# A gated cross-attention and table-weight FFN kernel: index spreads in three pieces, a reordered prologue, another last tile

## The chip, the cores and the metric

The kernel runs on one core of one Trainium2 chip. Its time is the device time of one execution in microseconds; the median of several is given. The engines are TensorE (PE; PEld is its weight load), VectorE (DVE), ScalarE (ACT), GpSimd (POOL) and SyncE (SP), which here only issues DMA transfers. DMA transfers run on 16 DMA engines; those issued by SP go through one queue (q1), in order.

## The reference

Shapes: x and ctx are (4, 256, 256), so there are 1024 tokens and 1024 keys of width 256; 16 heads of 16.

```python
q = (layernorm(x) @ Wq + bq) / 4 ; k, v = split(ctx @ Wkv + bkv)     # all 1024 tokens see all 1024 keys
q, k = fq_sym(q, per head and token), fq_sym(k, ...)                 # 127 levels
v = fq_sym(v, over the keys)
attn = fq_unsigned(softmax(q k^T))                                   # 255 levels
x = x + tanh(g_xattn) * ((attn @ v) @ Wp + bp)
y = layernorm(x)
W = lut[idx]                      # gate, up: 688 x 256; down: 256 x 688; lut has 16 entries
x = x + tanh(g_ffn) * ((silu(y Wg^T) * (y Wu^T)) Wd^T)
```

## The kernel before, in words

Tokens are cut into 8 tiles of 128. A **unit** u is one head of one tile, u = 16 t + h, 128 units in all. Every engine runs a loop over the units, written out by hand; what else it does beside a unit is placed by numbers such as `RESID`, `NEWTON`, `GU`. For a unit, TensorE computes scores (128 x 1024) into a PSUM buffer `S`, VectorE takes the row's extreme (`max_unit`), ScalarE takes the exponential into 16-bit integers (`exp_unit`), SP transposes a pair of units by DMA (`transpose_probs`), and TensorE multiplies them with v six units later (`times_v`). Probabilities have three pair rooms in the first half of the program's start and six later on. The first unit of a tile needs the tile's query, itself transposed by DMA (`transpose_q`) in the same SP queue.

**Decoding the FFN weights.** The indices (3 matrices) are made 16-bit (`indices_to_16_bits`), written to DRAM (`keep_indices`) as 16 rows, and read back with each row repeated on 8 partitions (`spread_indices`, two column ranges per matrix, six transfers in all). `mark_places` on VectorE compares a piece of them with the number of the partition's group of table entries, TensorE multiplies the marks with `pickers` (`decode_weights`), ScalarE stores, GpSimd adds three parts (`add_parts`). 30 pieces go beside units 1 to 32. The first two spreads are of matrix 0; the others stand in the SP loop at units 3, 7, 11 and 15:

```python
SPREADS = {3: (1, 0), 7: (1, 1), 11: (2, 0), 15: (2, 1)}
```

**The prologue** projects k, v and the first query, quantises k in four blocks (`quantise_keys`, `first_part` on ScalarE, `second_part` on VectorE, `repeat_lower_part` on GpSimd), transposes them by DMA, and then v. On SP the order is `keep_indices(0)`, `spread_indices(0, 0)`, `keep_indices(1)`, `keep_indices(2)`, four key blocks, the first query, `spread_indices(0, 1)`, two blocks of v.

**The end of a tile**: `normalise_o`, transpose, projection, `residual`, layer norm with the inverse root by three Newton steps on GpSimd (`newton`), transpose, gate and up projections (`gate_up`), `store_gate_up` with a tanh on ScalarE, `gate_times_up` on GpSimd, `down`, `result`, `store`. Inside the loop this work stands two tiles behind; for the last two tiles it stands after the loop.

Of the kernel before, what the change touches and what calls it, by code (L numbers as in the profile page):

```python
# [6 lines left out]
def gated_cross_attention_and_lut_ffn(  # L7
# [64 lines left out]
    WARM = 60  # L72
    LAG = 6
    TOUCH = 6

    with ExitStack() as ctx:
# [6 lines left out]
        def sem(name):  # L83
# [46 lines left out]
        parts = [sb(f"parts{i}", [P, 3, PARTS], fp32) for i in range(2)]  # L130
        same_row = sb("same_row", [P, IR], fp32)
# [38 lines left out]
        hT = vT[:, 1, 0:FCH * P]  # L170
        bias_row = vT[0:1, 0, 0:2 * C]
# [30 lines left out]
            yn_ready yT_ready yT_stored  # L202
# [14 lines left out]
        RES, STORE = 1, 2  # L217
        YTR = 1
# [62 lines left out]
        def _(sp):  # L281
# [4 lines left out]
            sp.dma_start(entry[:, :], lut.unsqueeze(0).broadcast_to([IR, VG, VP])).then_inc(s["in_entry"], 16)  # L286
            sp.dma_start(group_sb[:, :], group).then_inc(s["in_entry"], 16)
            sp.dma_start(x_sb[:, 1:NT, :], x.rearrange("(t p) c -> p t c", p=P)[:, 1:NT, :]).then_inc(s["in_x"], 16)
            for m in range(1, MATS):
                sp.dma_start(idx_sb[m], idx[m, :, :]).then_inc(in_idx[m], 16)  # L290

            def transpose_keys(b):
                sp.wait_ge(s["kparts_ready"], b + 1)
# [22 lines left out]

            def keep_indices(m):
# [19 lines left out]
            keep_indices(1)  # L337
            keep_indices(2)
            for b in range(KB):
                transpose_keys(b)  # L340
            transpose_q(0)
            spread_indices(0, 1)
            for m in V_ORDER:
                transpose_v(m)
            for u in range(NU):
                t, h = divmod(u, H)
                if u % 2:
                    transpose_probs(u // 2)
# [12 lines left out]
        def _(pool):  # L361
# [113 lines left out]
            def beside(u):  # L475
# [3 lines left out]
                if t == 0 and h < NT:  # L479
                    pool.tensor_tensor(x_sb[:, h, :], x_sb[:, h, :], bp_sb[:, :], ALU.add).then_inc(s["xbias_ready"], 1)  # L480
# [25 lines left out]
            repeat_lower_part(2)  # L506
            quantise_q(0, 2)
            repeat_lower_part(3)
# [14 lines left out]
            for p in (NT - 2, NT - 1):  # L523
                if p == NT - 1:
                    newton(p)
                for g in range(FG):
                    gate_times_up(p, g)

        @block.scalar
        def _(act):  # L530
            act.dma_start(wkv_sb[:, :, 0:C], Wkv.rearrange("(k p) n -> p k n", p=P)[:, :, 0:C]).then_inc(s["in_wk"], 16)
            act.dma_start(bias_row[:, 0:C], bkv[0:C].rearrange("(o n) -> o n", o=1)).then_inc(s["in_bias"], 16)
            act.dma_start(bias_row[:, C:2 * C], bq.rearrange("(o n) -> o n", o=1)).then_inc(s["in_bias"], 16)
            act.dma_start(wq_sb[:, :, :], Wq.rearrange("(k p) n -> p k n", p=P)).then_inc(s["in_wq"], 16)
# [5 lines left out]
            act.dma_start(wp_sb[:, :, :], Wp.rearrange("(k p) n -> p k n", p=P)).then_inc(s["in_wp"], 16)  # L540

# [41 lines left out]
            first_part(2)  # L583
            first_part(3)
            act.wait_ge(s["in_small"], 16 * 4)
            store_vT(0)
            indices_to_16_bits(2)
# [37 lines left out]
            def store_gate_up(p, g, bank):  # L625
                n = FG * p + g
                act.wait_ge(s["gate_up_ready"], n + 1)
                if n >= 2:
                    act.wait_ge(s["h_ready"], n - 1)
                if p and g == 0:  # L630
                    act.wait_ge(s["down_ready"], p)
                gu = gate_and_up[n % 2]
                nc.scalar.copy(gu[:, :, :].rearrange("p a b -> p (a b)"), bank).then_inc(s["gate_up_stored"], 1)  # L633
                act.wait_ge(s["gate_up_stored"], n + 1)
                nc.scalar.activation(hT[:, g * GU_W:(g + 1) * GU_W], gu[:, 0, :], ACT.Tanh, scale=0.5).then_inc(s["tanh_ready"], 1)
# [26 lines left out]
            for g in range(FG):  # L662
                store_gate_up(NT - 2, g, S[g][:, 0:2 * GU_W])
                if g == 1:
                    store_oT(NT - 1)
# [5 lines left out]
        def _(dve):  # L671
# [26 lines left out]
            def make_pickers():  # L698
                dve.wait_ge(s["consts"], 5)
                dve.wait_ge(s["in_entry"], 32)  # L700
                chain(nc.vector.tensor_reduce(same_row[:, :], ident[:, :].rearrange("p (r v) -> p r v", r=IR), AX.X, ALU.add), "entry_step", 1)
# [441 lines left out]
```

## Time and profile before

| | us |
|---|---|
| median of 3 runs (326.58 to 329.81) | 327.96 |
| the profiled execution's own time | 325.28 |
| its span in the profile | 323.5 |

| engine | busy, us of the span | share |
|---|---|---|
| TensorE matmul | 248.7 | 77% |
| VectorE | 236.2 | 73% |
| ScalarE | 207.1 | 64% |
| GpSimd | 166.6 | 51% |

The span is the time from the first to the last instruction of the profiled execution; 1.8 us lie around it. No engine is full over the whole span: the program has stages with different limits, so the stages are read one by one.

### The profile page before, as it was taken

How to read it: one execution, taken by the hardware profiler on the slowest of the kernel's cores; microseconds unless marked ns; L12 is line 12 of the kernel's file. 1: busy time of each engine (PE TensorE's matmuls, PEld its weight loads, DVE VectorE, ACT ScalarE, POOL GpSimd, SP SyncE). 2: the span in 40 equal slices, each digit the busy share in tenths (PEclk: the TensorE clock that was granted, in tenths of full speed). 3: DMA queues.
4: the chain of work that ended last, by engine and by line, in shares of the span. 5: the costliest groups of instructions: out<-in, count | busy, mean ns of one | idle time of the engine just before them, and what ended most of it. 6: DMA issues, size and time to landing. Idle time of an engine off the chain costs nothing. (4 is left out here: it accounts for less than half of the span.)

```text
span 323.5 us, 7187 instructions
## 1 busy us (share of the span) xinstructions
PE 248.7 (77%) x2672; PEld 172.7 (53%) x2672; DVE 236.2 (73%) x477; ACT 207.1 (64%) x386; POOL 166.6 (51%) x329
## 2 busy tenths in 40 slices
PE   7994017787418288779989989899999879968595
PEld 7651005554306145547657657657657556647484
DVE  1899637999809499968799799699799788870200
ACT  1355019765606377778789889879979958963112
POOL 1567710889616345594375375465466441354624
PEclk9999555755555555959999999999999979999959
DMA  7859999999988978779999999999999998964000
GB/s 269 269 204 240 202 223 197 205 180 211 223 165 183 190 145 122 98 151 186 195 152 203 220 182 176 227 178 184 247 155 207 204 207 166 191 142 88 18 0 16
DMA packets 166406, 56.79 MB, mean 176 GB/s; under 512 B 161378, under 2 KB 164580, under 8 KB 165604
## 3 DMA queue, kind: packets, MB, share of 16 engines
q1 hardware_dynamic: 164704, 55.15, 89.2%
q10 hardware_dynamic: 1668, 1.18, 1.2%
q8 instruction: 21, 0.34, 0.4%
q14 instruction: 13, 0.11, 0.1%
HBM read 13.85 MB, written 2.11 MB: 49 GB/s over the span
## 5 line engine op out<-in xcount | busy, mean ns | idle before, releaser
L773 DVE TENSOR_SCALAR_CACHE_REDUCE ctxT_sb<-S 128x1024 f16<-128x1024 f32 x128 | 152.8, 1218 | 31.5 <-PE S L937 30.8
L601 ACT ACTIVATE work<-S,ebias 128x1024 uint16<-128x1024 f32 x80 | 88.7, 1111 | 59.9 <-DVE ctxT_sb L773 59.2
L937 PE MATMUL S<-keysT,qT 64*128 64x512 f16 x256 | 57.0, 445 | 42.6 <-DMA qT<-qparts 27.8
L601 ACT ACTIVATE spread<-S,ebias 128x1024 uint16<-128x1024 f32 x48 | 53.1, 1110 | 6.3 <-DVE ctxT_sb L773 6.0
L469 POOL TENSOR_TENSOR vT<-vT 128x256 f32<-128x256 f32 x24 | 17.4, 727 | 57.0 <-ACT vT L633 57.0
L937 PEld LDWEIGHTS S<-keysT,qT 64*128 64x128 f16 x256 | 12.5, 95 | 62.4 <-DMA qT<-qparts 17.7
L764 DVE TENSOR_SCALAR marks<-spread,group_sb 128x1280 bf16<-128x1280 bf16 (+3 forms) x60 | 34.3, 612 | 7.5 <-issue 4.9
L443 POOL TENSOR_TENSOR parts<-parts 128x160 f32<-128x160 f32 (+3 forms) x30 | 15.7, 522 | 29.0 <-ACT parts L610 28.9
L1020 PE MATMUL S<-pickers,marks 128*128 128x48 bf16 (+1 forms) x536 | 25.1, 209 | 4.8 <-DVE marks L764 3.6
L1001 PE MATMUL B<-wd,vT 128*128 128x256 f32 x96 | 27.5, 414 | 1.3 <-POOL vT L473 0.7
L1020 PEld LDWEIGHTS S<-pickers,marks 128*128 128x128 bf16 (+1 forms) x536 | 22.3, 114 | 8.7 <-issue 4.2
L992 PE MATMUL B<-yT,wg 128*128 128x128 f32 x144 | 26.2, 306 | 0.2
L992 PE MATMUL B<-yT,wu 128*128 128x128 f32 x144 | 22.4, 279 | 0.0
L992 PEld LDWEIGHTS B<-yT,wg 128*128 128x128 f32 x144 | 19.6, 198 | 4.6 <-ACT yT L623 1.8
L960 PEld LDWEIGHTS A<-vint,spread 128*128 128x128 f16 x384 | 13.3, 96 | 13.9 <-issue 13.2
L960 PE MATMUL A<-vint,spread 128*128 128x16 f16 x384 | 16.7, 171 | 4.5 <-ACT oT L617 2.4
L1001 PEld LDWEIGHTS B<-wd,vT 128*128 128x128 f32 x96 | 17.2, 198 | 5.4 <-POOL vT L473 1.5
L992 PEld LDWEIGHTS B<-yT,wu 128*128 128x128 f32 x144 | 19.5, 197 | 0.0
L454 POOL TENSOR_SCALAR nt<-rs,var 128x1 f32<-128x1 f32 x24 | 8.2, 340 | 20.2 <-DVE rs L801 18.4
L473 POOL TENSOR_TENSOR vT<-vT 128x256 f32<-128x256 f32 x24 | 17.4, 724 | 2.0
L610 ACT COPY parts<-S 128x480 f32<-128x480 f32 (+3 forms) x30 | 15.2, 507 | 2.7 <-POOL wg L445 1.7
L806 DVE SCALAR_TENSOR_TENSOR x_sb<-B,tg2h,x_sb 128x256 f32<-128x256 f32 x8 | 3.9, 481 | 17.8 <-PE B L1001 17.8
(142 smaller groups left out, 450.7 us busy)
## 6 DMA issues: line engine op xcount, KB each, us to landing
spread<-idx_dram SPq DMA_DIRECT2D x2, 1472.0 KB, 10.1
spread<-idx_dram SPq DMA_DIRECT2D x2, 1376.0 KB, 10.2
spread<-idx_dram SPq DMA_DIRECT2D x2, 1280.0 KB, 9.0
idx_dram<-idx SPq DMA_DIRECT2D x3, 344.0 KB, 8.4
ctxT_sb<-ctxT SPq DMA_DIRECT2D x2, 512.0 KB, 4.6
out<-x_sb SPq DMA_DIRECT2D x8, 128.0 KB, 2.3
x_sb<-x SPq DMA_DIRECT2D x1, 896.0 KB, 13.6
wg<-idx SPq DMA_DIRECT2D x1, 688.0 KB, 7.2
```

The lines of the kernel that those rows point to most:

```text
L443: pool.tensor_tensor(part(0), part(0), part(1), ALU.add).then_inc(s["sum_step"], 1)
L469: pool.tensor_tensor(gu[:, 1, :], gu[:, 0, :], gu[:, 1, :], ALU.mult).then_inc(s["gated_ready"], 1)
L473: pool.tensor_tensor(h, h, gu[:, 1, :], ALU.mult).then_inc(s["h_ready"], 1)
L601: nc.scalar.activation(probs[pair_buffer(p)][:, j, :], score_buffer(u)[:, :], ACT.Exp, bias=ebias[u % 3][:, :], scale=-1.0, accum_out=psum ...
L610: nc.scalar.copy(parts[i % 2][0:rows, :, 0:cols], decode_bank(i)[0:rows, 0:3 * PARTS].rearrange("p (e c) -> p e c", e=3)[:, :, 0:cols]).th ...
L764: last = nc.vector.tensor_scalar(target, source, group_sb[:, v:v + 1], None, ALU.is_equal)
L773: nc.vector.tensor_scalar(junk[:, u % 2, :], score_buffer(u)[:, :], math.log(PMAX), None, ALU.add, ALU.min, accum_out=ebias[u % 3][:, :]). ...
L937: last = nc.tensor.matmul(score_buffer(u)[:, c * HALF:(c + 1) * HALF], qT[t % 2][c * R:(c + 1) * R, h, :], keysT[c * R:(c + 1) * R, h, :], ...
L960: last = nc.tensor.matmul(O[:, h * D:(h + 1) * D], probsT[pair_buffer(p)][:, j, i, :].bitcast(fp16), vint[:, i, h * D:(h + 1) * D], start= ...
L992: last = nc.tensor.matmul(bank[:, half + j * P:half + (j + 1) * P], w[:, k, c * P:(c + 1) * P], yT[:, k, :], start=(k == 0), stop=(k == CC ...
L1001: last = nc.tensor.matmul(B[:, 0:C], hT[:, c * P:(c + 1) * P], wd[:, c, :], start=(c == 0), stop=(c == FCH - 1))
L1020: last = nc.tensor.matmul(target, hot[i % HOTS][v][:, first:first + rows], pickers[:, v, :, :], start=(v == 0), stop=(v == VP - 1))
```

## The change

1. **Spreads in three pieces.** Each of the six spreads, and the load of the table, is issued as three transfers: 16 rows on 4 partitions each to partitions 32 to 95, 8 rows to 0 to 31 and 8 rows to 96 to 127. The partitions' group numbers and `pickers` follow (`same_part`).
2. **Prologue.** `keep_indices(1)` and `(2)` stand behind the first query's transpose; the indices of matrices 1 and 2 are loaded from ScalarE's queue; the biases are loaded ahead of the key weights; for key blocks 2 and 3 VectorE writes both lower parts itself; `make_pickers` comes after the last `second_part`; 36 warming matmuls in place of 60.
3. **The end.** The last pair is transposed unit by unit; the last tile's Newton steps and `gate_times_up` are on VectorE, into a buffer of their own (`hT_last`), and the second last tile's `down` has another PSUM bank; TensorE's order after the loop is new, with 24 warming matmuls.
4. **Bias additions.** `x + bp` is done for one tile per tile, at head 6, not for all eight beside the first eight units.

```diff
-    WARM = 60
+    WARM = 36
+    TAIL_TOUCH = 24
+        hT_last = spread[0][:, IC - 2 * FCH * P:IC].bitcast(fp32)
+        def down_bank(p):
+            return S[0][:, 0:C] if p == NT - 2 else B[:, 0:C]
+        SPREAD_PARTS = ((slice(0, IR), slice(0, VG // 2), P // 4),
+                        (slice(0, IR // 2), slice(VG // 2, VG), 0),
+                        (slice(IR // 2, IR), slice(VG // 2, VG), 3 * P // 4))
...
             def transpose_keys(b):
-                sp.wait_ge(s["kparts_ready"], b + 1)
+                if b < 2:
+                    sp.wait_ge(s["kparts_ready"], b + 1)
+                else:
+                    sp.wait_ge(s["klo_ready"], b + 1)
...
+            def transpose_last(u):
+                p, j = divmod(u, 2)
+                i = pair_buffer(p)
+                sp.wait_ge(s["probs_ready"], u + 1)
+                if j == 0:
+                    sp.wait_ge(s["pv_ready"], 2 * (pair_before(p) + 1))
+                sp.dma_start_transpose(probsT[i][:, j, :, :], probs[i][:, j, :]).then_inc(s["last_landed"] if j else probsT_landed[i], 16)
...
-                sp.dma_start(spread[m % 2][:, cols], idx_dram[m, :, cols].unsqueeze(1).broadcast_to(
-                    [IR, VG, cols.stop - cols.start])).then_inc(in_spread[m][c], 16)
+                for rows, groups, first in SPREAD_PARTS:
+                    n = rows.stop - rows.start
+                    sp.dma_start(spread[m % 2][first:first + 4 * n, cols], idx_dram[m, rows, cols].unsqueeze(1).broadcast_to(
+                        [n, VG // 2, cols.stop - cols.start])).then_inc(in_spread[m][c], 16)
...
             keep_indices(0)
             spread_indices(0, 0)
-            keep_indices(1)
-            keep_indices(2)
             for b in range(KB):
                 transpose_keys(b)
             transpose_q(0)
+            keep_indices(1)
+            keep_indices(2)
             spread_indices(0, 1)
...
-                if t == 0 and h < NT:
-                    pool.tensor_tensor(x_sb[:, h, :], x_sb[:, h, :], bp_sb[:, :], ALU.add).then_inc(s["xbias_ready"], 1)
+                if h == XBIAS:
+                    pool.tensor_tensor(x_sb[:, t, :], x_sb[:, t, :], bp_sb[:, :], ALU.add).then_inc(s["xbias_ready"], 1)
...
+            def invert_std2(p):
+                dve.wait_ge(s["magic_ready"], p + 1)
+                n = 0
+                for i in range(3):
+                    a, b = rs[i], rs[i + 1]
+                    chain(nc.vector.tensor_scalar(nt1[:, :], a[:, :], a[:, 0:1], var2[:, 0:1], ALU.mult, ALU.mult), "last_newton", n + 1)
+                    chain(nc.vector.tensor_scalar(nt2[:, :], nt1[:, :], -0.5, 1.5, ALU.mult, ALU.add), "last_newton", n + 2)
...
+            def gate_times_up(p, g):
+                n = FG * p + g
+                gu, h = gate_and_up[n % 2], hT_last[:, g * GU_W:(g + 1) * GU_W]
+                dve.wait_ge(s["gate_up_stored"], n + 1)
+                chain(nc.vector.tensor_tensor(gu[:, 1, :], gu[:, 0, :], gu[:, 1, :], ALU.mult), "last_gated", g + 1)
+                dve.wait_ge(s["tanh_ready"], n + 1)
+                nc.vector.scalar_tensor_tensor(h, h, 1.0, gu[:, 1, :], ALU.add, ALU.mult).then_inc(s["last_h_ready"], 1)
...
+            second_part(3)
             make_pickers()
-            second_part(3)
...
-        "group": np.stack([np.arange(128) % 8, np.arange(128) % 8 + 8], axis=1).astype(np.float32),
+        "group": np.stack([group, group + 8], axis=1).astype(np.float32),
```

SP's queue from the first index write to the first pair of probabilities. `idx_dram<-idx` is a `keep_indices`, `spread<-idx_dram` a spread, `keysT`, `qT` and `vint` are the transposes of keys, query and v; before:

```order
10 L319 DMA idx_dram<-idx 128x1376
11 L328 DMA spread<-idx_dram 128x1x5120
12 L319 DMA idx_dram<-idx 128x1376 x2
13 L294 DMA_TRANSPOSE keysT<-work 128x16x128 x4
14 L306 DMA_TRANSPOSE qT<-qparts 128x16x128
15 L328 DMA spread<-idx_dram 128x1x5888
16 L299 DMA_TRANSPOSE vint<-vTint 128x8x128 x2
```

Now:

```order
9 L342 DMA idx_dram<-idx 128x1376
10 L352 DMA spread<-idx_dram 64x1x5120
11 L352 DMA spread<-idx_dram 32x1x5120 x2
12 L309 DMA_TRANSPOSE keysT<-work 128x16x128 x4
13 L321 DMA_TRANSPOSE qT<-qparts 128x16x128
14 L342 DMA idx_dram<-idx 128x1376 x2
15 L352 DMA spread<-idx_dram 64x1x5888
16 L352 DMA spread<-idx_dram 32x1x5888 x2
17 L314 DMA_TRANSPOSE vint<-vTint 128x8x128 x2
```

The two index writes have moved from ahead of the keys to behind the query, ahead of the second spread, and a spread is three transfers.

TensorE between the last tile's transposed attention result (`A<-ident,onorm`) and its transposed layer norm (`A<-ident,yn`); `S<-yT,wg` and `S<-yT,wu` are gate and up, `B<-wp_sb,oT` is `project_o`, `wd` stands in `down`. Before:

```order
449 L966 MATMUL A<-ident,onorm 128x128 x2
450 L992 MATMUL S<-yT,wg 128x128 x2
451 L992 MATMUL S<-yT,wu 128x128 x2
452 L992 MATMUL S<-yT,wg 128x128 x2
453 L992 MATMUL S<-yT,wu 128x128 x2
454 L985 MATMUL B<-wp_sb,oT 128x256 x2
455 L1001 MATMUL B<-wd,vT 128x256 x6
456 L966 MATMUL A<-ident,yn 128x128 x2
```

Now:

```order
447 L1027 MATMUL A<-ident,onorm 128x128 x2
448 L1053 MATMUL S<-yT,wg 128x128 x2
449 L1053 MATMUL S<-yT,wu 128x128 x2
450 L1046 MATMUL B<-wp_sb,oT 128x256 x2
451 L1053 MATMUL S<-yT,wg 128x128 x2
452 L1053 MATMUL S<-yT,wu 128x128 x2
453 L1053 MATMUL S<-yT,wg 128x128 x2
454 L1053 MATMUL S<-yT,wu 128x128 x2
455 L1065 MATMUL S<-wd,vT 128x256 x4
456 L1027 MATMUL A<-ident,yn 128x128 x2
```

One chunk of gate and up, not two, stands ahead of the projection; two stand behind it with four of the six `down` chunks, and the last two of those have gone behind the transpose.

## Rows read from the trace of the kernel before

**Rows 1.** Two stages, by engine: busy us, granted TensorE clock, DMA share, GB/s

```profile
57.00:87.00 30.00, 22.94 (x322) 14.92 (x320) 29.24 (x51) 20.43 (x39) 25.33 (x39) 0.56 1.12 204
146.00:195.20 49.20, 46.20 (x506) 31.93 (x505) 43.30 (x87) 42.01 (x81) 27.06 (x53) 0.99 1.06 188
```

**Rows 2.** Timeline from 22 to 47 us: start, duration, engine, line, operation

```profile
22.08 0.54 SPq L328 DMA_DIRECT2D spread<-idx_dram  x1
22.66 7.27 SPq L319 DMA_DIRECT2D idx_dram<-idx  x2
...
28.59 0.26 DVE L707 TENSOR_TENSOR pickers<-same_row,entry_hi 128x96 bf16<-128x96 f32 x1
...
29.97 10.67 SPq L294 DMA_TRANSPOSE keysT<-work  x4
...
37.48 0.15 DVE L845 TENSOR_SCALAR tg2h<-tg 128x1 f32<-128x1 f32 x1
...
40.69 1.87 SPq L306 DMA_TRANSPOSE qT<-qparts  x1
...
43.79 8.47 SPq L299 DMA_TRANSPOSE vint<-vTint  x2
...
45.83 1.22 DVE L773 TENSOR_SCALAR_CACHE_REDUCE ctxT_sb<-S 128x1024 f16<-128x1024 f32 x1 [8.21 <-PE S L937]
```

**Rows 3.** Windows of first loads and first spread; spreads' KB and us to landing

```profile
15.00:18.00 3.00, 2.27 (x14) 1.37 (x14) 2.01 (x4) 2.56 (x6) 2.00 (x3) 1.00 1.03 406
23.00:29.00 6.00, 5.20 (x13) 1.98 (x11) 5.73 (x12) 2.79 (x4) 5.38 (x8) 1.00 0.95 220
```

```profile
spread<-idx_dram SPq DMA_DIRECT2D x1, 1280.0 KB, 8.2
...
spread<-idx_dram SPq DMA_DIRECT2D x2, 1376.0 KB, 10.2
```

**Rows 4.** Timeline around the second tile's start, 83 to 110 us

```profile
83.65 8.01 SPq L314 DMA_TRANSPOSE work<-work  x1
...
91.70 1.92 SPq L306 DMA_TRANSPOSE qT<-qparts  x1
...
96.81 1.23 DVE L773 TENSOR_SCALAR_CACHE_REDUCE ctxT_sb<-S 128x1024 f16<-128x1024 f32 x1 [9.06 <-PE S L937]
...
109.75 0.49 DVE L764 TENSOR_SCALAR marks<-spread,group_sb 128x1024 bf16<-128x1024 bf16 x1 [4.92 <-issue]
```

**Rows 5.** VectorE's marks by stage, 57:87 and 109:128 us: busy, mean ns

```profile
L764 DVE TENSOR_SCALAR marks<-spread,group_sb 128x1280 bf16<-128x1280 bf16 (+1 forms) x23 | 16.1, 739 | 0.7 <-PE S L1020 0.7
...
L764 DVE TENSOR_SCALAR marks<-spread,group_sb 128x1024 bf16<-128x1024 bf16 x18 | 8.9, 536 | 4.9 <-issue 4.9
```

**Rows 6.** Timeline of the end, 290 to 323.5 us, and a window of it

```profile
290.56 2.16 SPq L314 DMA_TRANSPOSE ctxT_sb<-work  x1
...
297.68 0.42 DVE L782 TENSOR_TENSOR onorm<-A,rsum 128x256 f32<-128x256 f32 x1 [6.86 <-PE A L960]
...
300.22 1.03 PE L985 MATMUL B<-wp_sb,oT 128*128 128x256 f32 x4
...
302.86 0.15 DVE L801 TENSOR_SCALAR rs<-bits 128x1 int32<-128x1 int32 x1
...
306.36 1.22 POOL L462 TENSOR_SCALAR yn<-x_sb,mv,rs 128x256 f32<-128x256 f32 x1
...
308.78 1.22 PE L992 MATMUL S<-yT,wg 128*128 128x128 f32 x4 [0.46 <-ACT yT L623]
...
318.98 0.72 POOL L473 TENSOR_TENSOR vT<-vT 128x256 f32<-128x256 f32 x1
...
319.75 1.13 PE L1001 MATMUL B<-wd,vT 128*128 128x256 f32 x4 [0.73 <-POOL vT L473]
320.92 0.48 DVE L806 SCALAR_TENSOR_TENSOR x_sb<-B,tg2h,x_sb 128x256 f32<-128x256 f32 x1 [15.72 <-PE B L1001]
```

```profile
309.00:312.00 3.00, 3.00 (x15) 3.00 (x16) 0.00 (x0) 0.00 (x0) 0.00 (x0) 0.50 0.00 0
```

More of the change, by code:

```diff
@@ L285, in _ @@
             sp.dma_start(idx_sb[0], idx[0, :, :]).then_inc(in_idx[0], 16)
[L286 removed]
+            for rows, groups, first in SPREAD_PARTS:
+                sp.dma_start(entry[first:first + 4 * (rows.stop - rows.start), :], lut[groups, :].unsqueeze(0).broadcast_to(
+                    [rows.stop - rows.start, VG // 2, VP])).then_inc(s["in_entry"], 16)
             sp.dma_start(group_sb[:, :], group).then_inc(s["in_entry"], 16)
             sp.dma_start(x_sb[:, 1:NT, :], x.rearrange("(t p) c -> p t c", p=P)[:, 1:NT, :]).then_inc(s["in_x"], 16)
[L289 to L290 removed]
             def transpose_keys(b):
[L293 removed]
+                if b < 2:
+                    sp.wait_ge(s["kparts_ready"], b + 1)
+                else:
+                    sp.wait_ge(s["klo_ready"], b + 1)
                 sp.dma_start_transpose(keysT[:, :, b * P:(b + 1) * P].bitcast(u16),
@@ L327, in spread_indices @@
                 cols = slice(0, HEAD_COLS[m]) if c == 0 else slice(HEAD_COLS[m], IC)
-                sp.dma_start(spread[m % 2][:, cols], idx_dram[m, :, cols].unsqueeze(1).broadcast_to(
-                    [IR, VG, cols.stop - cols.start])).then_inc(in_spread[m][c], 16)
+                for rows, groups, first in SPREAD_PARTS:
+                    n = rows.stop - rows.start
+                    sp.dma_start(spread[m % 2][first:first + 4 * n, cols], idx_dram[m, rows, cols].unsqueeze(1).broadcast_to(
+                        [n, VG // 2, cols.stop - cols.start])).then_inc(in_spread[m][c], 16)
             def store(t):
@@ L540, in _ @@
             act.dma_start(wp_sb[:, :, :], Wp.rearrange("(k p) n -> p k n", p=P)).then_inc(s["in_wp"], 16)
+            for m in range(1, MATS):
+                act.dma_start(idx_sb[m], idx[m, :, :]).then_inc(in_idx[m], 16)
             def indices_to_16_bits(m):
@@ L661, in _ @@
             store_yT(NT - 2)
-            for g in range(FG):
+            store_gate_up(NT - 2, 0, S[0][:, 0:2 * GU_W])
+            store_oT(NT - 1)
+            for g in range(1, FG):
                 store_gate_up(NT - 2, g, S[g][:, 0:2 * GU_W])
-                if g == 1:
-                    store_oT(NT - 1)
             store_yT(NT - 1)
@@ L725, in second_part @@
                 z = zq[b % 2].rearrange("p (j h d) -> p j h d", j=2, h=H)
-                nc.vector.tensor_tensor(k[:, :, :, 2, :], z, k[:, :, :, 0, :], ALU.subtract).then_inc(s["klo_ready"], 1)
+                if b < 2:
+                    nc.vector.tensor_tensor(k[:, :, :, 2, :], z, k[:, :, :, 0, :], ALU.subtract).then_inc(s["klo_ready"], 1)
+                else:
+                    for j in range(2):
+                        last = nc.vector.tensor_tensor(k[:, j, :, 2:4, :], z[:, j, :, :].unsqueeze(2).broadcast_to([P, H, 2, D]),
+                                                       k[:, j, :, 0:2, :], ALU.subtract)
+                    last.then_inc(s["klo_ready"], 1)
             def query_scale(n):
@@ L998, in down @@
                 for c in chunks:
-                    if c % FB == 0:
+                    if c % FB == 0 and p < NT - 1:
                         pe.wait_ge(s["h_ready"], FG * p + c // FB + 1)
-                    last = nc.tensor.matmul(B[:, 0:C], hT[:, c * P:(c + 1) * P], wd[:, c, :], start=(c == 0), stop=(c == FCH - 1))
+                    elif c % FB == 0:
+                        pe.wait_ge(s["last_h_ready"], c // FB + 1)
+                    h = hT if p < NT - 1 else hT_last
+                    last = nc.tensor.matmul(down_bank(p), h[:, c * P:(c + 1) * P], wd[:, c, :], start=(c == 0), stop=(c == FCH - 1))
                 if FCH - 1 in chunks:
@@ L1118 @@
     rows_of_16 = lambda i: i.reshape(-1, 16, i.shape[1]).transpose(1, 0, 2).reshape(128, -1)
+    p = np.arange(128)
+    group = p % 4 + 4 * (p // 32 % 3 == 0)
     arrays = {
```

107 lines of the change are left out of this document (64 added, 43 removed).

## The prediction

> **What bounds the kernel now.** I read the windows by stage first, then the timeline of the places where an engine that should be full is not. In the steady part (146 to 195 us) two tiles take 49.2 us, 1.54 us a unit, with VectorE busy 43.3 of it and the DMA engines at 188 GB/s [rows 1]. The change touches nothing that sets this pace, and the six later tiles of the loop stay as they are. The gain or loss is in three other places: the start, the first two tiles, where the weights are decoded, and the end.
>
> At the start the reader is to see SP's queue. The key transposes begin only at 29.97, behind the two index writes that take the queue from 22.66 to 29.9, since the second waits for indices that ScalarE converts late. The four key blocks then take 10.67 us, the query follows at 40.69, and VectorE's first score unit starts at 45.83 after 8.21 us of waiting [rows 2]. VectorE itself was ready at 37.63 (37.48 + 0.15) [rows 2].
>
> In the first two tiles DMA is the limit. From 57 to 87 us its share is 1.12 and it moves 204 GB/s [rows 1]. A pair's transpose queued behind a spread holds the queue for 8.01 us, the second tile's query is issued at 91.70, and VectorE stands for 9.06 us before it starts that tile at 96.81. It stands again for 4.92 us before 109.75, when the last spread lands [rows 4]. Once DMA no longer holds it, VectorE's two marks of 536 ns and one maximum of 1.22 us per unit are the next limit [rows 2, 5].
>
> **Part by part: the spread's pieces.** The first spread runs nearly alone from 23 to 29 us at 220 GB/s with a DMA share of 0.95, while the plain first loads reach 406 GB/s at a share of 1.03 [rows 3]. So a spread in its present form keeps the engines occupied at half their rate. Whether the pieces escape this, no row shows. One end is 1.0 of the present time, if nothing changes; the other is 220/406, about 0.5, if all pieces run like plain loads. I take 0.75. The piece of 16 rows has half of the bytes and, with 16 rows on its outer dimension, may run like the loads. The pieces of 8 rows have the other half and less to divide among 16 engines, so I leave them the old rate: half at 0.5 and half at 1.0.
>
> At 220 GB/s the three sizes (1280, 1472 and 1376 KB; the middle one is the rest of the same matrix, 5888 of its 11008 columns) take 6.0, 6.9 and 6.4 us, so a quarter saved is 1.5, 1.7 and 1.6 us. Twelve more issues on SP, at 0.54 us for one that isn't held [rows 2], are 6.5 us of issue time in all. I cost them at nothing, because the packets of the piece ahead are still draining behind them (8.2 us to landing for the first spread [rows 3]). Without that cover they cost about 1 us a spread.
>
> **The start.** The first spread goes out at 22.08 as before. Its packets are gone by 22.66 + 4.5 = 27.1, the keys take 10.67, and the query goes out at 37.8, which is 2.9 us earlier; key block 3 is ready in time, since its step stood right behind 28.85 even before [rows 2] and loses a GpSimd operation. VectorE must now wait for the last `first_part` ahead of `make_pickers`, which ended at 28.85 (28.59 + 0.26) before the last key step [rows 2]. It loses at most the 3 us or so of that block and is ready at about 40.5, still ahead of the first scores at 42.9: hidden by 2 us. Moved loads, bias order and fewer warming matmuls all lie ahead of 22.08, where the index write is the last to arrive. I cost them at zero, with 2 us to either side.
>
> Behind the query the queue now has the two index writes, 688 KB or 3.2 us at 220 GB/s, ahead of the second spread, which saves 1.7. So v and the first pair come not 2.9 but 2.9 - 3.2 + 1.7 = 1.4 us earlier than before, when v's issue ended at 52.26 (43.79 + 8.47) [rows 2].
>
> **The first two tiles.** Three spreads stand ahead of the second tile's query: 1.5 + 1.7 + 1.6 = 4.8 us. The query comes 1.4 + 4.8 = 6.2 us earlier, and tile 2 starts at 90.6, not 96.81. VectorE would be ready near 84.8 (96.81 - 9.06 = 87.75, less 2.9), so the wait stays with the queue. The last spread takes 1.6 us off the 4.92 us wait: 7.8 us so far. Behind that VectorE is full and nothing more is gained. The bias additions leave the first eight units of GpSimd. Marks are 739 ns there and 536 ns later [rows 5], so moving them can give VectorE 1 or 2 us, but they shorten only the wait for the query: zero now, more if the queue is no longer last. The new wait of `residual` for its own tile's addition has nothing behind it that is late, since head 6 is six units ahead of head 12.
>
> **The end.** The last pair goes out at 290.56 and the normalisation starts at 297.68, because TensorE has 32 gate and up matmuls between [rows 6]. Now 16 are ahead of the last products. The unit's own transpose should land about 4 us after issue, so the normalisation is near 295.3: 2.4 us. The projection stood at 300.22, two chunks behind the transposed result; with one chunk it is 0.9 us less, but TensorE then waits a little for ScalarE's copy. I count 0.6: 3.0 us so far. From the first guess at 302.86 to the end of `yn` at 307.58 (306.36 + 1.22) GpSimd takes 4.6 us [rows 6]. VectorE's same small operation is 0.15 us with about 0.04 between [rows 6]; nine are 1.7 us and `yn` 0.3: 2.6 less, 5.6 in all, and the gate and up matmuls start at 303.2, not 308.78. They run at a granted clock of 0.50 there, the lower level of 1.2 GHz, after TensorE had waited for `yn`; four groups take some 3.4 us at 0.50 and 1.8 at 1.0. With four `down` chunks ahead of them and a shorter wait I expect the full clock, 2 us less, but two `down` chunks come between, 0.7 more. Behind them GpSimd's three operations on the last pair of chunks end at 319.70 (318.98 + 0.72) and TensorE's last two chunks begin at 319.75 [rows 6]. At 0.72 for a product and about 0.4 for the scaling they are 1.9 us, against two of VectorE of about 0.48 (its length for `result` on the same 128 x 256 [rows 6]), the first of them beside ScalarE's tanh. With these 1.4 us the end is 5.6 + 2.0 - 0.7 + 1.4 = 8.3 us shorter. Bounds: 5, if the clock stays low and the half transpose lands no sooner; 10.
>
> **Sum** against the profiled execution's 325.28: 325.3 - 7.8 - 8.3 = 309.2. That execution lies 2.7 us under the median of 327.96, against which the result is measured: 327.96 - 16.1 = **312 us**.
>
> **Rivals.** (a) *All pieces run at the load rate*, 0.5 of a spread's time. Another quarter is 1.5 + 1.7 + 4.8 + 1.6 = 9.6 us: 302. For it: 406 GB/s [rows 3]. Against it: a piece of eight rows. The Trainium skill (DMA: Bandwidth & Descriptors, "Why a DMA increments its semaphore by 16 and not by 1") says that a copy runs on the largest number of engines up to 16 that divides both slowest dimensions, the lowest-numbered ones. By that rule both small pieces share eight engines, this case is out and the 0.75 case stands; no row of before has such a transfer.
>
> (b) *The pieces gain nothing*: the rate is a matter of reading 16 rows eight times, not of where they land. Then 9.6 us are missing: 321.5, with the end and 0.6 us as the gain. The same page (Rules for kernel authors) speaks against the change: transfers to disjoint partition halves serialise, use one of 128 partitions. The trace shows only the half rate of the one transfer, and no run here shows pieces yet.
>
> (c) *The pieces are slower*, the case on the other side: if the small pieces each run at half of the present rate, a spread takes 1.5 times its time, in the queue ahead of every pair. Each quarter is 9.6 us, so that is 28.8 us more than my sum: 341. The kernel is slower than before from a factor of 0.75 + 0.25 x 16.1/9.6 = 1.17 on. Against it: even the present form fills half the rate with all 16 rows.
>
> (d) *The end gives only 5 us* and some gain at the start is lost to the later VectorE: 315 to 317.
>
> **Chances.** The forecast 0.46, (a) 0.24, (b) 0.15, (d) 0.10, (c) 0.05. The range takes in (a), (d) and (b) but not (c): 301 to 322. Under 1% (3.3 us) this kernel's measurement can't tell a difference. Faster by over 1% are the forecast, (a), (d) and most of (b): 0.91; within 1%: 0.05; slower: 0.04.
>
> **What would show it.** The first score maximum starts near 43 us and the second tile's near 90; near 81 would be (a), near 96 (b). The key transposes follow the first spread directly. The rate from the first spread's start to its landing is near 290 GB/s in my case, 220 in (b). The steady tiles keep 24.6 us. The granted clock in the last gate and up group is 1.00. From the last exponential to the last result there are 22 us, not 31. Wrong would make it: a new wait of VectorE for its pickers, a steady pace that changes, or a queue that isn't last in the first two tiles.

## The result and the profile after

The changed kernel takes 312.88 us (median of 4 runs, 311.38 to 314.68), the kernel before 328.88 us in the same session (4 runs, 326.58 to 331.23). The ratio is 0.9515, 95% interval 0.9427 to 0.9604: **faster, by 16.0 us between the medians**, where 16.1 us were predicted. Ratios are taken from the executions outside a slower state that some fall into, and medians from all, so a ratio isn't exactly the quotient of the medians. The profiled execution took 313.16 us with a span of 311.0, against 325.28 and 323.5, so the two traces show only 12.1 of the 16.0. The kernel before ran in 325.4 to 331.8 us in all, and its profiled execution is one of the shortest.

The start, as in [rows 2]:

```profile
21.73 2.08 SPq L352 DMA_DIRECT2D spread<-idx_dram  x3
23.85 13.93 SPq L309 DMA_TRANSPOSE keysT<-work  x4
37.07 0.15 DVE L899 TENSOR_SCALAR tg2h<-tg 128x1 f32<-128x1 f32 x1
37.83 2.26 SPq L321 DMA_TRANSPOSE qT<-qparts  x1
41.23 2.12 SPq L352 DMA_DIRECT2D spread<-idx_dram  x3
43.06 1.23 DVE L807 TENSOR_SCALAR_CACHE_REDUCE ctxT_sb<-S 128x1024 f16<-128x1024 f32 x1 [5.84 <-PE S L995]
```

The key transposes follow the spread directly, the query goes out at 37.83 (40.69 before) and the first maximum starts at 43.06 (45.83). VectorE is ready at 37.22, not at 40.5.

The second tile's start and the last spread, as in [rows 4], and the decoding stage by engine (columns as in [rows 1]):

```profile
80.41 6.27 SPq L329 DMA_TRANSPOSE work<-work  x1
86.72 2.01 SPq L321 DMA_TRANSPOSE qT<-qparts  x1
91.41 1.23 DVE L807 TENSOR_SCALAR_CACHE_REDUCE ctxT_sb<-S 128x1024 f16<-128x1024 f32 x1 [8.78 <-PE S L995]
103.94 0.88 DVE L798 TENSOR_SCALAR marks<-spread,group_sb 128x1024 bf16<-128x1024 bf16 x2 [4.52 <-issue]
...
57.00:80.00 23.00, 17.82 (x277) 11.92 (x276) 22.93 (x41) 16.11 (x32) 17.33 (x27) 0.64 1.17 225
```

The second tile starts 5.4 us earlier than before (96.81), but VectorE waits for it nearly as long as before, 8.78 us (9.06). The last line is the one to learn from: VectorE is busy for 22.93 of the 23 us in which the first tile is decoded.

The end, as in [rows 6]:

```profile
285.37 3.01 SPq L338 DMA_TRANSPOSE ctxT_sb<-work  x2
290.71 0.42 DVE L816 TENSOR_TENSOR onorm<-A,rsum 128x256 f32<-128x256 f32 x1 [4.89 <-PE A L1021]
292.56 1.03 PE L1046 MATMUL B<-wp_sb,oT 128*128 128x256 f32 x4
295.20 0.15 DVE L834 TENSOR_SCALAR rs<-bits 128x1 int32<-128x1 int32 x1
297.63 0.49 DVE L848 TENSOR_SCALAR yn<-x_sb,mv,rs 128x256 f32<-128x256 f32 x1
299.08 0.71 PE L1053 MATMUL S<-yT,wg 128*128 128x128 f32 x4 [0.46 <-ACT yT L646]
305.40 2.96 PE L1065 MATMUL B<-wd,spread 128*128 128x256 f32 x12
308.40 0.48 DVE L860 SCALAR_TENSOR_TENSOR x_sb<-B,tg2h,x_sb 128x256 f32<-128x256 f32 x1 [1.22 <-PE B L1065]
```

### The profile page after: what moved, and what is told of

The parts are those of the page before. It is cut to its first block and busy times, and to the rows that moved or that the text cites. A ratio compares the mean times of both kernels' runs of the same rounds, so it can differ in the third digit from the quotient of the medians.

```text
span 311.0 us, 7210 instructions
## 1 busy us (share of the span) xinstructions
PE 240.4 (77%) x2672; PEld 167.3 (54%) x2672; DVE 240.6 (77%) x496; ACT 206.9 (67%) x386; POOL 157.9 (51%) x308
## 5 line engine op out<-in xcount | busy, mean ns | idle before, releaser
L995 PE MATMUL S<-keysT,qT 64*128 64x512 f16 x256 | 55.5, 433 | 41.8 <-DMA qT<-qparts 25.7
L495 POOL TENSOR_TENSOR vT<-vT 128x256 f32<-128x256 f32 x21 | 15.3, 729 | 47.0 <-ACT vT L658 47.0
L798 DVE TENSOR_SCALAR marks<-spread,group_sb 128x1280 bf16<-128x1280 bf16 (+3 forms) x60 | 33.3, 596 | 6.8 <-issue 4.5
L1084 PE MATMUL S<-pickers,marks 128*128 128x48 bf16 (+1 forms) x536 | 23.4, 202 | 3.8 <-DVE marks L798 3.5
L1084 PEld LDWEIGHTS S<-pickers,marks 128*128 128x128 bf16 (+1 forms) x536 | 20.7, 109 | 6.9 <-DVE marks L798 3.6
L1065 PE MATMUL B<-wd,vT 128*128 128x256 f32 x72 | 21.4, 421 | 0.0
L480 POOL TENSOR_SCALAR nt<-rs,var 128x1 f32<-128x1 f32 x21 | 7.2, 343 | 19.5 <-DVE rs L834 18.0
L499 POOL TENSOR_TENSOR vT<-vT 128x256 f32<-128x256 f32 x21 | 15.2, 726 | 1.7
L633 ACT COPY parts<-S 128x480 f32<-128x480 f32 (+3 forms) x30 | 15.3, 509 | 1.0 <-POOL wd L471 1.0
L624 ACT ACTIVATION_READ_ACCUMULATOR work<-S,ebias 128x1 f32 x80 | 15.7, 196 | 0.0
L1065 PEld LDWEIGHTS B<-wd,vT 128*128 128x128 f32 x72 | 13.0, 201 | 2.5 <-issue 1.4
```

Source lines behind the costliest of these rows:

```text
L495: pool.tensor_tensor(gu[:, 1, :], gu[:, 0, :], gu[:, 1, :], ALU.mult).then_inc(s["gated_ready"], 1)
L499: pool.tensor_tensor(h, h, gu[:, 1, :], ALU.mult).then_inc(s["h_ready"], 1)
L624: nc.scalar.activation(probs[pair_buffer(p)][:, j, :], score_buffer(u)[:, :], ACT.Exp, bias=ebias[u % 3][:, :], scale=-1.0, accum_out=psum ...
L633: nc.scalar.copy(parts[i % 2][0:rows, :, 0:cols], decode_bank(i)[0:rows, 0:3 * PARTS].rearrange("p (e c) -> p e c", e=3)[:, :, 0:cols]).th ...
L798: last = nc.vector.tensor_scalar(target, source, group_sb[:, v:v + 1], None, ALU.is_equal)
L995: last = nc.tensor.matmul(score_buffer(u)[:, c * HALF:(c + 1) * HALF], qT[t % 2][c * R:(c + 1) * R, h, :], keysT[c * R:(c + 1) * R, h, :], ...
```

## The experiments

The table gives each run's median and ratio to the kernel before (95% interval), and from its trace: when the first spread goes out; from there to the end of unit 0's maximum (line 807 after, 773 before; start and length of its row); from that to the end of units 15, 16 and 20; from unit 20 to 127; from 127 to the end of the span. All in us.

```
run                median  ratio (interval)      out  to u0   u0-15  u0-16  u0-20 u20-127  end
before             328.88  1                    22.08  24.97  38.87  50.99  64.72  177.5  34.2
after              312.88  .9515 (.9427-.9604)  21.73  22.56  36.57  48.35  61.67  178.3  26.7
e1 pieces only     321.44  .9830 (.9801-.9859)  21.10  25.23  38.89  48.83  61.87  177.4  34.4
e2 all but pieces  318.18  .9721 (.9674-.9768)  21.00  22.92  36.96  51.54  66.54  179.1  26.8
e3 end only        318.78  .9769 (.9724-.9813)  21.72  25.61  38.86  51.89  65.39  177.2  26.6
e4 start only      323.68  .9909 (.9876-.9942)  20.06  23.30  36.95  53.10  66.43  177.7  34.5
e5 two halves      315.92  .9675 (.9614-.9735)  21.25  22.29  36.96  51.55  64.57  177.2  26.7
e6 row halves      355.98 1.0854 (1.0795-1.0913) 22.60 28.92  51.96  72.66  91.30  175.7  35.6
e7 writes first    316.54  .9656 (.9594-.9718)  21.82  24.24  36.95  49.72  62.17  177.1  28.3
e8 biases first    314.22  .9587 (.9542-.9632)  23.06  22.94  38.08  49.73  63.32  176.9  26.9
e9 query first     311.42  .9502 (.946-.9544)   22.28  22.63  36.57  42.37  59.92  177.7  28.4
e10 six and two    312.54  .9551 (.9511-.959)   20.66  21.49  36.56  51.51  66.17  176.9  26.6
e11 e9 and e10     312.16  .951  (.9466-.9554)  20.80  21.55  36.56  42.34  63.77  176.6  26.7
e12 spreads 3+4    309.29  .9427 (.9378-.9475)  23.24  22.64  36.99  42.99  58.28  177.3  28.4
```

### The change in three parts: e1 to e4

e1 puts the pieces alone into the kernel before, e2 takes them out of the changed one:

```diff
-                sp.dma_start(spread[m % 2][:, cols], idx_dram[m, :, cols]...broadcast_to([IR, VG, ...]))
+                for rows, groups, first in SPREAD_PARTS:
+                    sp.dma_start(spread[m % 2][first:first + 4 * n, cols], idx_dram[m, rows, cols]...)
```

> The kernel before with the three-piece spreads, the entry load in pieces and the new group table, and nothing else. My theory (a spread takes 0.75 of its time, revised by the trace of the changed kernel to about 1.1 us saved on each of three spreads): the max of unit 15 comes 3 to 5 us earlier than in the kernel before (85.93 there), the last spread's wait shortens by at most 1.6, the end is as before; 2.5 to 5 us off the whole, 0.985 to 0.992 of the time. Rival (b), the pieces gain nothing and the issues take SyncE's time: the max of unit 15 at 85.5 to 87, ratio 0.998 to 1.003. Rival (c), slower pieces: above 1.00, the second tile's query late by more than 1 us.

> The changed kernel with every spread in one transfer again (and the old group table). My theory: units 15 and 20 end 3 to 4.5 us later than in the changed kernel (80.87 and 105.96 there), and the end is 2.5 to 5 us later, 316 to 318 us in a profiled run. Rival (b): within 1 us of the changed kernel. A rival on the start: if the first spread in one transfer keeps the first pair's transposes back, the first pair too comes later, by up to 1 us.

Measured: e1 is 5.8 us under its kernel before (327.22 in that session), e2 5.3 over the changed kernel (6.7 by the ratios, as the sessions differ). The place is the same in both: up to unit 15 the pieces bring 0.0 and 0.4 us, at unit 16 2.2 and 3.2, at unit 20 2.9 and 4.9. e3's trace, with the old start and whole spreads like the kernel before, differs from it by 0.9 at unit 16 and 0.7 at unit 20, so single traces scatter by that much. My expectation for unit 15 was wrong in both runs, and e1's two windows say what the pieces do while the first spread runs (same columns):

```profile
22.00:26.00 4.00, 4.00 (x11) 1.78 (x10) 3.86 (x8) 0.18 (x1) 3.55 (x6) 1.00 0.82 277
26.00:30.00 4.00, 1.81 (x5) 0.50 (x3) 3.83 (x8) 4.00 (x5) 3.04 (x5) 1.00 0.41 141
```

First 277 GB/s, up to 385 in one microsecond, and then a tail at a share of 0.41: half of the engines have nothing left to do. Before, the whole spread ran at 0.95 and 220 [rows 3]. A higher rate at first isn't a shorter spread. The trace's DMA packets of the first spread, 128 of 10240 bytes in every form, give the length of one (median), the time from the first one's start to the last one's end, and the engine time (all packet lengths added, divided by 16 engines):

```
                 packet ns   first to last us   engine time us
before              764           6.10              5.67
e2 whole            778           6.33              5.85
e1 pieces           385           6.45              3.99
after, pieces       385           6.47              3.98
e5 two halves       746           6.29              5.59
e10 six and two     672           5.62              5.21
e6 row halves       700          10.74              5.17
```

In pieces the first spread takes as long as whole, or a little longer. What gets smaller is the engine time, by a third. So the gain is not that a spread is over sooner by itself; in the decoding stage, where the DMA share is above 1 (1.12 before [rows 1]), less engine time can make the queue faster. That this is the way it comes is argued from these numbers and not tested by a run.

e3 is the kernel before with the new end alone, e4 with the prologue and the bias additions alone (`WARM`, the index loads on ScalarE's queue, `keep_indices(1)` and `(2)` behind the query, the repeated lower part on VectorE, the new order of bias loads and pickers, `XBIAS`).

> The kernel before with the new end alone (the last pair's transposes unit by unit, Newton steps, yn and the last tile's gate products on VectorE, the second last tile's down projection in its own bank, TensorE's new order and its 24 warming products). My theory: nothing moves before the last exponential (290.5 us), and the time from it to the end falls from 33 to about 25.5 us: 7 to 8.5 us off, 0.974 to 0.979. Rival (d), the end only 5: 0.985. If part of the end's gain needs the rest of the change, the tail stays above 27 us.

> The kernel before with the reordered prologue and the bias additions tile by tile, and neither pieces nor new end. My theory (the first score maximum 2.9 us earlier, the first pair 1.4 us earlier, as the two index writes now stand ahead of the second spread): 1.4 to 2.8 us off the whole, 0.991 to 0.996. If the first pair's lateness decides instead of the query: at most 1.4. If the bias additions moved out of the first tile matter: units 0 to 7 run closer together and the gain is over 3 us.

e3: the end takes 26.6 us in place of 34.2, all of it behind the last exponential, and needs nothing of the rest. e4: unit 0 comes 1.7 us earlier after the spread's issue and the first tile is 1.9 shorter, but unit 16 gives back 2.1 of unit 0's time and more: with whole spreads the query waits in the queue and comes no earlier. Measured from the first spread's issue, e4's trace is as long as that of the kernel before (301.8 and 301.4). Its 3.5 us in the medians are real, but no trace locates them. The three ratios multiply to 0.9516, the whole change's: in the time, the parts don't help or hinder each other measurably.

### What makes a piece fast: e5, e6, e10

e5 and e10 change the changed kernel, and the partitions' group numbers and `pickers` follow; e6 changes the kernel before. The entries are rows, groups and first partition (e10: groups and first partition, with all rows; e6 is written in the same form for comparison):

```diff
-  ((0:16, 0:4, 32), (0:8, 4:8, 0), (8:16, 4:8, 96))
+  ((0:16, 0:4, 0), (0:16, 4:8, 64))        # e5
+  ((0:6, 0), (6:8, 96))                    # e10
+  ((0:8, 0:8, 0), (8:16, 0:8, 64))         # e6
```

> The changed kernel with every spread in two pieces of 16 rows for half of the groups each (partitions 0 to 63 and 64 to 127) in place of three. The bytes are the same, each piece has 16 rows and reaches half of the partitions. Theory A (what saves time is that a piece with 16 rows is dealt to all engines at once, the small ones don't matter): as the changed kernel or up to 1 us better, unit 16 ends at 92 to 93. Theory B (what saves time is that two transfers to different partitions are in flight, so the engines reach more ports at once): as in the changed kernel too only if two are enough. Theory C (each half alone reaches half of the ports, so the rate is no better than with the whole): units 15 to 20 as in the kernel with whole spreads, unit 16 at 95.5, 316 to 318 us in all. The first spread, which runs nearly alone, shows the rate: 220 GB/s in C, 290 and more in A and B.

> The kernel before with each spread in two pieces of 8 rows and all 8 groups (the same layout and group table, the same bytes). If a piece with 8 rows on its outer dimension is given to 8 engines only and both pieces to the same 8 (rival (c)), the first spread takes about twice as long (12 us rather than 6 at 23 us), each of the later ones 5 us more, and the kernel takes 340 us or more. If pieces of 8 rows are dealt to all engines, or the two pieces to different ones: within 3 us of the kernel before, on the lower side if two transfers at once help.

> The changed kernel with each spread in two pieces of all 16 rows: six groups to partitions 0 to 95 and two groups to partitions 96 to 127. All pieces have 16 rows. If the uneven load of the small pieces (8 rows, a DMA share near 0.45 in the tail of a spread) is what keeps the three pieces from more, this is 0.5 to 2 us better than the changed kernel: unit 16 at 91 to 92. If only pieces on partitions 32 to 95 run fast, it is as the whole spreads or the two halves: unit 16 at 95, 316 us. The first spread's windows show the rate: 220 GB/s for no better than whole.

The windows of the first spread in e2 (whole), e5, e10 and e6, in this order:

```profile
23.00:28.00 5.00, 5.00 (x13) 2.16 (x12) 4.28 (x6) 2.37 (x4) 4.47 (x6) 1.00 1.01 229
```

```profile
23.00:28.00 5.00, 4.08 (x10) 1.52 (x8) 4.34 (x6) 3.87 (x5) 4.80 (x4) 1.00 1.00 230
```

```profile
23.00:28.00 5.00, 5.00 (x13) 2.28 (x12) 4.27 (x6) 2.19 (x4) 4.47 (x6) 1.00 1.02 225
```

```profile
26.00:31.00 5.00, 2.71 (x7) 0.93 (x5) 4.82 (x9) 4.28 (x5) 4.21 (x6) 1.00 0.51 127
```

e6 is the clearest: the same bytes, all groups, only 8 rows in each transfer, and the share falls to 0.51, the rate to 127 GB/s, the pair behind each spread is held 12.0 to 14.4 us (6.8 to 8.1 before) and the kernel is 28.7 us slower than before. Both transfers use the same half of the engines, as the share stays at a half with two of them issued; rival (c)'s mechanism exists. Its 28.8 us are not a hit, though: they were counted from my sum, where a spread takes 0.75 of its time, to 1.5. e6's first spread takes 10.74 us for 6.10, a factor of 1.76; three quarters more at the prediction's 9.6 us for each are 29 us from the kernel before, so that price is about right. The changed kernel's two small pieces do run at half of the engines as well. Yet their packets take 385 ns like those of the large piece, and e6's take 700.

e5 shows that it isn't the 16 rows alone: two pieces of 16 rows on partitions 0 to 63 and 64 to 127 run at 230 GB/s and 746 ns a packet, nearly like the whole, and unit 16 is at 51.55 like the whole's 51.54. So theory A is out, and B as well, at least for these two transfers. What the fast pieces differ in is the partitions where they land. Between e5 and e2 there are still 2.0 us at unit 20 which I have no cause for, and their ratios, 0.9675 and 0.9721, can't be told apart.

The Trainium skill has a rule that bears on it (SBUF — State Buffer, "Door 1: the DMA port swizzle"): bandwidth depends on how many of 16 ports the partitions reach, and partitions 0 to 63 reach only one half of them, 64 to 127 the other, while by the same table 32 to 95 reach all. The trace agrees for these three ranges: 746 ns a packet for the halves, 385 in the form with the piece on 32 to 95, and 317 GB/s in the best microsecond of e5 against 385 in e1's. It isn't the whole answer: by that table the range 0 to 127 of the whole spread and 0 to 95 of e10's large piece reach all ports too, and their packets take 778 and 672 ns. So theory C as I wrote it doesn't explain the slow whole. Which partitions the engines write at the same moment may decide it, but no run here tests that, and none shows the ports themselves.

e10 has even work for all engines, but its large piece covers 0 to 95 and isn't fast: 225 GB/s, unit 16 at 51.51. Its total can't be told from the changed kernel's all the same, and it is clear of e2's, the same kernel with whole spreads (up to 0.9590, from 0.9674). Its trace is 0.9 us longer than the changed kernel's. It loses 3.2 and 4.5 us at units 16 and 20; it gets back 1.1 between the first spread's issue and unit 0 (21.49, and 21.55 in e11), where its first spread is the shortest of all, and 1.4 from unit 20 to 127, where the traces differ by up to 2.5 us without an edit there. So fast packets are not the only way to the pieces' gain; what pays in e10 stays open.

### The steps of the start: e7 and e8

```diff
             spread_indices(0, 0)
+            keep_indices(1)
+            keep_indices(2)      # e7: both here, no longer behind transpose_q(0)
             for b in range(KB):
...
-                if h == XBIAS:
-                    pool.tensor_tensor(x_sb[:, t, :], ...
+                if t == 0 and h < NT:      # e8
+                    pool.tensor_tensor(x_sb[:, h, :], ...
```

> The changed kernel with the two later index writes again ahead of the key transposes. Before the change this stood for 2.9 us of the query in my prediction. If it is this edit that brings the first score maximum forward, it comes 1.5 to 3.5 us later than in the changed kernel (44.3 for its end) and so does the end, 1.5 to 3 us. If instead the other edits of the prologue (the repeated lower part moved to VectorE, the indices loaded by ScalarE's queue) do it: under 1 us.

> The changed kernel with the eight bias additions again in the first eight units. My prediction gave their move nothing. The run with the start alone is 3.7 us early at the end of unit 0 and 5.2 at unit 8, so 1.5 us come up in these units. If the additions on GpSimd are what costs it, unit 8 ends 1 to 2 us later here than in the changed kernel (63.2) and the marks of the first tile take longer (707 ns there, 739 in the kernel before); the second tile's start, set by the query behind the spread, moves by less than 0.5 and so does the end. If not, unit 8 is within 0.3.

e7: unit 0 comes 1.7 us later after the spread (24.24 and 22.56). In the queue the query goes out 18.1 us after the spread, as before (18.6), and 16.1 in the changed kernel: the index writes' place is 2.0 of the 2.5 us. By unit 20 2.2 us are lost, and the end takes another 1.6 for the clock (below). In the medians it is 3.7 us, with intervals that overlap a little. e8: the first tile takes 1.5 us more (38.08 and 36.57), and the mark rows from 47 to 85 us show how, in the changed kernel and in e8:

```profile
L798 DVE TENSOR_SCALAR marks<-spread,group_sb 128x1280 bf16<-128x1280 bf16 (+1 forms) x28 | 17.3, 658 | 2.3 <-PE S L1084 2.3
```

```profile
L798 DVE TENSOR_SCALAR marks<-spread,group_sb 128x1280 bf16<-128x1280 bf16 (+1 forms) x29 | 19.2, 701 | 2.3 <-PE S L1084 2.3
```

With GpSimd's eight additions beside them the marks take 701 ns and not 658: 28 x 43 ns = 1.2 us of a VectorE that has none to spare. The mean mixes two widths: the marks of 1280 columns take 704 ns and not 679, the two of 768 columns 672 and not 386. It passes on to unit 20 (1.6 us), beyond the 0.5 that I allowed; the medians, 314.22 and 312.88, can't tell.

### The place in the queue: e9, e11, e12

```diff
-        SPREADS = {3: (1, 0), 7: (1, 1), 11: (2, 0), 15: (2, 1)}
+        SPREADS = {3: (1, 0), 7: (1, 1), 13: (2, 0), 15: (2, 1)}   # e9; e12: 13 and 14
-                n = queries_at(u - 8)
+                n = queries_at(u - (6 if u < H else 8))
```

> The changed kernel with the second tile's query put on SyncE's queue right behind the pair of units 10 and 11, and the third spread of the two tiles, which stood there, behind the next pair. No byte is added or left out. The query is ready at 76.33 in the changed kernel's trace and goes out at 86.72. If the place in the queue is what the second tile waits for (in the first tile VectorE is busy 22.93 of 23 us from 57 to 80, so no spread holds that tile), the query goes out near 78.3, unit 16 ends at 84.5 to 87 and not at 92.64, and a part of it is given back at unit 20, whose last spread can't be moved forward by as much: unit 20 ends at 100 to 103 (105.96), the whole is 3 to 6 us shorter than the changed kernel, 307 to 310. If the DMA engines' total work until the last spread lands is the limit: unit 20 at 105 to 106.5 and no gain.

> Both edits together, the query ahead of the third spread and the six and two groups. If the six and two groups are no worse than the three pieces: as the query's run alone or up to 1.5 us better, 306 to 309. If they are like whole spreads, the pieces' part is lost only at the last spread, as the query no longer waits for a spread: 1.5 to 3 us more than the query's run alone.

> The run with the query first, and the last spread moved ahead of the pair of units 14 and 15, so that the third and fourth spread stand together on SyncE's queue. In the run before, the last spread goes out at 94.18, after a pair that is held 6.28 us behind the third, and VectorE waits 8.75 us for it before 102.81. If the queue's place is what makes it late, it goes out near 88 and lands near 98: unit 20 ends at 100 to 102 rather than 104.83, and 2.5 to 4 us come off, 306 to 308. If the DMA engines' work up to there is the limit (share 1.14 and 1.10 from 80 to 106 us), the last spread lands later than by the queue, and unit 20 ends at 103 to 105.5: within 1 us of the run before. If the pair held back by both spreads stops the exponentials (three pairs of rooms), units 18 to 20 come later and all is given back.

SyncE's queue and VectorE's waits in e9:

```profile
79.50 3.58 SPq L321 DMA_TRANSPOSE qT<-qparts  x1
83.17 2.27 SPq L329 DMA_TRANSPOSE work<-work  x1
85.54 2.16 SPq L352 DMA_DIRECT2D spread<-idx_dram  x3
87.79 6.28 SPq L329 DMA_TRANSPOSE ctxT_sb<-work  x1
94.18 2.04 SPq L352 DMA_DIRECT2D spread<-idx_dram  x3
...
86.06 1.22 DVE L807 TENSOR_SCALAR_CACHE_REDUCE ctxT_sb<-S 128x1024 f16<-128x1024 f32 x1 [2.69 <-PE S L995]
...
102.81 0.88 DVE L798 TENSOR_SCALAR marks<-spread,group_sb 128x1024 bf16<-128x1024 bf16 x2 [8.75 <-issue]
```

The query goes out 7.2 us earlier than in the changed kernel and unit 16 ends 6.0 us earlier after unit 0: the place in the queue was what the second tile waited for. At unit 20 1.8 us of it are left: the wait moved to the last spread (8.75 us, 4.52 in the changed kernel), and in the medians nothing can be told. In e12 the last spread stands directly behind the third, and the wait for it is shorter:

```profile
87.16 4.19 SPq L352 DMA_DIRECT2D spread<-idx_dram  x6
91.45 10.35 SPq L329 DMA_TRANSPOSE ctxT_sb<-work  x1
...
102.14 0.88 DVE L798 TENSOR_SCALAR marks<-spread,group_sb 128x1024 bf16<-128x1024 bf16 x2 [6.50 <-issue]
```

From unit 0 to unit 20 it takes 58.28 us, 3.4 less than the changed kernel, though less of that comes after unit 16 than I expected of the queue alone (15.3 us, 17.6 in e9): the last spread still lands late, with the DMA engines at a share of 1.07 and 1.21 from 80 to 93 and 93 to 106 us. That their work is what is left is argued, not tested. e12 has the lowest median, 309.29 us (307.57 to 311.98, 6 runs), 3.6 us under the changed kernel's (2.9 by the ratios); the two intervals to the kernel before, up to 0.9475 and from 0.9427, overlap a little. e11 loses at the last spread what e9 gains on the query, as its expectation has it (63.77 and 59.92 at unit 20), yet its total is e9's within the scatter.

## Why the prediction was right, and where it was not

The time and the sign are right. The spread's pieces and the end were priced too high, two steps were wrong in their reason, and that the total agrees to 0.1 us is luck.

**The spread's pieces.** Named: 0.75 of a spread's time, 4.8 us at the query and 1.6 at the last spread. Measured: 2.2 to 3.2 at unit 16 and 0.7 to 1.7 more at unit 20. In the queue, the spacing from one spread to the next is 11.05 and 11.21 us after and 11.91 and 11.97 in e2, the spacing to the query 8.54 and 9.65: 0.9, 0.8 and 1.1 us for each spread, not 1.6. The large piece does run at the load rate, as I took it. But I left the small pieces the present rate with all engines: they run at half of the engines (a share of 0.41 in e1's second window), and this tail stands ahead of the transpose behind it. That is the term that was too large. The prediction's own sign for it failed: not 290 GB/s from the first spread's start to its end but 203 (1280 KB in 6.47 us), under the 215 of before. What the pieces did save is engine time, 3.98 us for 5.85. Rival (c) was out because the large piece pays for the small ones; the factor of 1.17 from which it decides was passed by e6 alone. The rule against two transfers to disjoint partition halves (the Trainium skill, DMA: Bandwidth & Descriptors, "Rules for kernel authors") holds for just that in the first spread's rate: 230 GB/s for e5's halves, 229 for the whole. It doesn't carry over to other parts: three transfers to 32 to 95, 0 to 31 and 96 to 127 beat the one, 0.983 in e1. Rival (b) calls its gain "the end and 0.6 us", but its own figures leave 16.1 - 9.6 = 6.5 us, less than the end alone; e2, which is that case, is at 0.9721, some 319 us.

**"In the first two tiles DMA is the limit"** was wrong for the first tile. VectorE is full there (22.93 of 23 us, and 29.24 of 30 already in the row of before that the prediction read for DMA [rows 1]), and so the pieces bring nothing before the second tile's query. Only the query and the last spread wait on the queue. As VectorE is full, the moved bias additions, "zero now", are worth 1.5 us to unit 15 (e8).

**The start.** The query was to go out 2.9 us earlier and does by 2.86, 2.5 of it counted from the spread's issue, and 2.0 of that is the index writes (e7). The way there was wrong: 1.5 of the 2.9 were a shorter first spread, gone at 27.1. It ends at 29.6, and the keys hold the queue for 13.93 us, not 10.67. In e2, with whole spreads, the query goes out 15.7 us after the spread and with pieces 16.1, so the pieces bring nothing here, and the number was met by luck. Nor were the added issues free at the start: from the first spread's issue to the query it is 19.5 us in e1 and 18.6 before. The pickers cost VectorE nothing, it was ready at 37.2. The first pair goes out 1.1 us earlier (51.16, 52.30 before; 1.4 predicted).

**The sum to unit 20** was 7.8 us and is 5.8: unit 20's maximum ends at 105.96, before at 111.77. 5.0 of it reach the last exponential.

**The end** was 8.3 us and is 7.5. From the last exponential (290.53, 285.53) to `onorm` 2.0 us (2.4), to the projection 0.7 more (0.6), Newton steps and `yn` 2.9 us long in place of 4.7, so 1.8 less (2.6 predicted: of each step's three operations the first takes 0.27 us, not 0.15, and the third 0.21; `yn` takes 0.49, not 0.3). Another 0.2 lies between `yn` and the gate products. The part behind the gate and up start, 12.6 us before and 9.8 after, is 2.8 less (2.7 predicted), at the full clock of 2.4 GHz:

```profile
299.00:302.00 3.00, 2.92 (x22) 2.82 (x23) 0.21 (x1) 0.83 (x3) 0.00 (x0) 1.00 0.00 0
```

So the traces have 12.1 us (12.5 in their spans) where I summed 16.1, and the medians have 16.0. The traces of e1, e3 and e4 lie on their medians (321.8, 318.4 and 323.7 with the 1.8 around the span), that of the kernel before 2 to 3.6 us under its own. Where its typical execution spends these us no trace shows. My sum missed the traces by 4.0 us, and this made up for it: against the medians it was right by luck.

## What to carry to other kernels

Before costing a faster transfer, look for the engine that is full in the same stretch: a gain in a queue counts only at the places where someone waits for the queue. In these runs a transfer's rate depended on how many engines its outer dimension fed (8 rows: half of them) and on which partitions it wrote; a DMA share near 0.5 marks the first, a share near 1 at half the GB/s of a plain load the second. Take a transfer's length from its first packet to its last: a high rate at its start can have a slow tail behind it. And a wait for something small, like the query here, is cheaper to end by its place in the queue than by speeding up the transfers ahead of it, as long as the next wait isn't for those.

## What the hardware showed

- Two transfers of 8 rows each, both on the same half of the engines: 127 GB/s at a share of 0.51, with 229 at 1.01 for the same bytes in one transfer.
- A packet of 10240 bytes took 385 ns in the three pieces and 672 to 778 ns in the other forms; the first spread as a whole took 6.1 to 6.5 us in both cases.
- Three pieces take SyncE 2.0 to 2.5 us to issue in the changed kernel, one whole spread 0.54 to 1.4 us in the kernel before.
- In e7, e9 and e12 TensorE's clock was granted at 0.50 (1.2 GHz) for some 3 us after the last transposes landed, with the same work that has 1.00 in the changed kernel, and after nearly the same wait: 0.81 to 0.89 us there, 0.83 in the changed kernel. The end took 28.3 to 28.4 us and not 26.7. No run shows what decides it. In e12:

```profile
288.00:291.00 3.00, 3.00 (x16) 3.00 (x15) 0.37 (x1) 0.37 (x1) 0.16 (x1) 0.50 0.00 0
```

- The first spread went out between 20.06 and 23.24 us in these executions, with hardly any relation to the edits. A single trace can't tell 2 us at the start.
